# Macaron block on one core: weight transfers begun by SyncE, setup as a planned step on two engines, separate chunk lists for the two expert stages

### Which function is being tuned?

```python
# x: (16, 512, 128); 8 experts, hidden 256, two experts per token; 8 heads of 32; latent rank 64
def ffn(x):
    probs = softmax(x @ gate_w.T + gate_b)
    topk_vals, topk_idx = top_k(probs, 2)
    h = relu(einsum('bsd,edh->bseh', x, w1) + b1)
    expert_out = einsum('bseh,eho->bseo', h, w2) + b2
    return sum(take_along_axis(expert_out, topk_idx[..., None], 2) * topk_vals[..., None], 2)
def attn(x):
    q = x @ Wq.T;  kv = x @ Wkv_down.T;  k = kv @ Wk_up.T;  v = kv @ Wv_up.T
    return concat_heads(softmax(q k^T * 32 ** -0.5) v) @ Wo.T
x = x + 0.5 * ffn(layernorm(x))
x = x + attn(layernorm(x))
x = x + 0.5 * ffn(layernorm(x))
```

### Which lines change?

1. ScalarE begins only the two transfers of the gate. SyncE begins the others, in a new planned step `weights` placed behind the load of the first batch; the eight transfers of b1 become one.
2. The setup of TensorE, VectorE and ScalarE becomes a planned step `setup` behind the first batch's logits. ScalarE now makes the rounded copies (`up_T`, `wqkv_h`, `wo_T`, b2's high parts) and VectorE subtracts them.
3. GpSimd makes the identity and the ones first, with a semaphore of their own, and then the zeros and the other constants. The zeroing of the slots in memory is begun after the packed weights' store.
4. Stage A and stage C have chunk lists of their own; the sum of each is 16 batches, as before.
5. The wanted times and some costs that the planner assumes are replaced, so the order of every engine differs.

```diff
-CHUNKS = (1,1,2,3,3,3,2,1)
+A_CHUNKS, C_CHUNKS = (1, 1, 2, 3, 3, 3, 3), (3, 3, 3, 3, 2, 1, 1)
+CHUNKS = A_CHUNKS + C_CHUNKS
...
-PERIOD, FIRST_B = 37.27, 75.39
+PERIOD, FIRST_B = 37.85, 79.43
...
-LOAD_AHEAD, W_AHEAD = 89.62, -15.32
+LOAD_AHEAD, W_AHEAD = 119.34, -21.07
...
+    wanted["A", 0, "load", 0], wanted["A", 0, "weights", 0], wanted["A", 0, "setup", 0] = -1000.0, -999.0, -998.0
...
-    after(("A", 0, "pack", 0), ("A", 0, "top1", 0))
+    after(("A", 0, "weights", 0), ("A", 0, "load", 0), part=0)
+    after(("A", 0, "setup", 0), ("A", 0, "weights", 0), ("A", 0, "logits", 0))
+    for key in (("A", 0, "pack", 0), ("A", 0, "dh", 0), ("B", 0, "q", 0), ("A", 0, "top1", 0)):
+        after(key, ("A", 0, "setup", 0))
+    for k in range(2):
+        first_part(("A", 0, "blank", k), ("A", 0, "pack", 0))
...
+            def weights(at):                       # SyncE
+                sp.dma_start(pack[:, :, 0:HID], w1.rearrange("e p h -> p e h")).then_inc(experts_in, 16)
+                for dst, src in (
+                    (wq_raw, wq.rearrange("(g p) d -> p g d", p=P)), (wo_raw, wo),
...
+                sp.dma_start(b1_all, b1.rearrange("e h -> (e h)").partition_broadcast(P)).then_inc(experts_in, 16)
...
             act.dma_start(gate_bias[:], gate_b.partition_broadcast(P)).then_inc(gate_in, 16)
-            act.dma_start(pack[:, :, 0:HID], w1.rearrange("e p h -> p e h")).then_inc(experts_in, 16)
-            for e in range(EXPERTS):
-                act.dma_start(b1_all[e // 4][:, e % 4, :], b1[e].partition_broadcast(P)).then_inc(experts_in, 16)
-            for u in range(UNITS):
-                act.dma_start(pack[:, :, W2C + u * D:W2C + (u + 1) * D], w2[:, u * P:(u + 1) * P, :].rearrange("e p d -> p e d")
-                              ).then_inc(experts_in, 16)
...
+            def setup(at):                         # ScalarE
+                act.wait_ge(setup_pe, 3)
+                act.activation(up_T, psum[5][0:RANK, :], ACT.Copy).then_inc(setup_act, 1)
+                act.activation(wqkv_h[:, 0, :], psum[7][:, 0:HD], ACT.Copy).then_inc(setup_act, 1)
...
+            def setup(at):                         # VectorE
+                dve.wait_ge(consts_made, 1)
+                dve.wait_ge(setup_act, 3)
+                V_.tensor_tensor(wqkv_l[:, 0, :], psum[7][:, 0:HD], wqkv_h[:, 0, :].bitcast(F32), ALU.subtract).then_inc(setup_dve, 1)
...
+            def setup(at):                         # TensorE
+                before = order["PE"][:order["PE"].index(at.step)]
+                pe.wait_ge(a_done, max(counts["a_full", step] for step in before if step[2] in A_STEPS))
+                pe.wait_ge(d_done, max(counts["d_full", step] for step in before if step[2] in D_STEPS))
+                turn_attention()
+                sum_experts()
```

More of the change, by code:

```diff
@@ L18 @@
 GROUPS = HEADS // GROUP
-CHUNKS = (1,1,2,3,3,3,2,1)
-FIRST = tuple(sum(CHUNKS[:c]) for c in range(len(CHUNKS)))
-CHUNK_OF = tuple(c for c, m in enumerate(CHUNKS) for _ in range(m))
+A_CHUNKS, C_CHUNKS = (1, 1, 2, 3, 3, 3, 3), (3, 3, 3, 3, 2, 1, 1)
+CHUNKS = A_CHUNKS + C_CHUNKS
+CHUNKS_OF = {"A": range(len(A_CHUNKS)), "C": range(len(A_CHUNKS), len(CHUNKS))}
+FIRST = tuple(sum(CHUNKS[CHUNKS_OF[s][0]:c]) for s in "AC" for c in CHUNKS_OF[s])
+CHUNK_OF = {s: tuple(c for c in CHUNKS_OF[s] for _ in range(CHUNKS[c])) for s in "AC"}
 DENSE = {"A": 0, "C": len(CHUNKS) - 1}
@@ L37, in routed_chunks @@
 def routed_chunks(s):
-    return [c for c in range(len(CHUNKS)) if c != DENSE[s]]
+    return [c for c in CHUNKS_OF[s] if c != DENSE[s]]
 def n_quads(c):
@@ L146 @@
 PARTS = {
-    "norm": ((("DVE", 1.75), ("ACT", 0.45)), 0.0), "scaled": ((("DVE", 1.9),), 0.0),
+    "norm": ((("DVE", 2.0), ("ACT", 0.45)), 0.0), "scaled": ((("DVE", 2.5),), 0.0),
     "xT": ((("PE", 0.45), ("ACT", 0.48), ("DVE", 0.61)), 0.0), "xTf": ((("PE", 0.45), ("ACT", 0.48)), 0.0),
@@ L161 @@
     "y": ((("PE", 2.1), ("ACT", 0.48)), 0.0), "ystore": ((("SP", 0.48),), 4.2),
-    "gat": ((("POOL", 2.5),), 3.0), "comb": ((("DVE", 2.4),), 0.0), "store": ((("SP", 0.48),), 2.5),
+    "gat": ((("POOL", 2.5),), 3.0), "comb": ((("DVE", 3.5),), 0.0), "store": ((("SP", 0.48),), 2.5),
+    "weights": ((("SP", 6.0),), 6.0), "setup": ((("PE", 3.0), ("ACT", 3.0), ("DVE", 8.0)), 0.0),
     "blank": ((("SP", 0.48),), 8.0), "pack": ((("SP", 0.48),), 12.0), "dload": ((("SP", 0.48),), 12.0),
@@ L193, in all_steps @@
     wanted = {}
-    for b in range(sum(CHUNKS)):
+    for b in range(sum(A_CHUNKS)):
         wanted.update(wanted_attention(b))
     for s in "AC":
-        for c in range(len(CHUNKS)):
+        for c in CHUNKS_OF[s]:
             wanted.update(wanted_experts(s, c))
@@ L218, in then @@
             return "B", b - 1, name, k
-        if CHUNK_OF[b] == DENSE["A"]:
-            after(now("norm"), ("A", CHUNK_OF[b], "dy", EXPERTS - 1))
+        if CHUNK_OF["A"][b] == DENSE["A"]:
+            after(now("norm"), ("A", CHUNK_OF["A"][b], "dy", EXPERTS - 1))
         else:
@@ L268, in all_steps @@
     for s in "AC":
-        for b in range(sum(CHUNKS)):
-            c = CHUNK_OF[b]
+        for b in range(sum(A_CHUNKS)):
+            c = CHUNK_OF[s][b]
             if s == "A":
@@ L306, in all_steps @@
                 after((s, b, "store", 0), (s, b, "comb", 0))
-        for c, m in enumerate(CHUNKS):
+        for c in CHUNKS_OF[s]:
+            m = CHUNKS[c]
             steps[s, c, "top1", 0].takes.append("route")
@@ L322, in all_steps @@
             after((s, c, "rank2", 0), (s, c, "rank1", 0), (s, c, "gate", 0))
-            if c >= C_RING:
+            if c - C_RING in CHUNKS_OF[s]:
                 old = c - C_RING
                 after((s, c, "rank2", 0), *[(s, FIRST[old] + j, "comb", 0) for j in range(CHUNKS[old])])
-            after((s, c, "scat", 0), (s, c, "rank2", 0), *[(s, c - 1, "xload", q) for q in range(n_quads(c - 1) if c else 0)])
+            after((s, c, "scat", 0), (s, c, "rank2", 0), *[(s, c - 1, "xload", q) for q in range(n_quads(c - 1) if c > CHUNKS_OF[s][0] else 0)])
             if c == routed_chunks(s)[0]:
@@ L507, in assert_reuse @@
 def assert_reuse(order):
+    at_setup = {engine: order[engine].index(("A", 0, "setup", 0)) for engine in ("PE", "ACT", "DVE")}
+    for ring, engine in RELEASES.items():
+        names = D_STEPS if ring == "d" else A_STEPS
+        assert all(step in order[engine][:at_setup[engine]] for step in order["PE"][:at_setup["PE"]] if step[2] in names)
     at = {engine: {step: n for n, step in enumerate(order[engine])} for engine in ENGINES}
@@ L525, in assert_reuse @@
                 later(("B", b, following, n), ("B", b, name, k))
-    for c, m in enumerate(CHUNKS):
-        for s in "AC":
+    for s in "AC":
+        for c in CHUNKS_OF[s]:
+            m = CHUNKS[c]
             later((s, c, "top1", 0), *[(s, FIRST[c] + j, "logits", 0) for j in range(m)])
@@ L544, in assert_reuse @@
                 later(following, first)
-    for b in range(1, sum(CHUNKS)):
+    for b in range(1, sum(A_CHUNKS)):
         def now(name, k=0):
@@ L561, in assert_reuse @@
     for s in "AC":
-        for b in range(1, sum(CHUNKS)):
+        for b in range(1, sum(A_CHUNKS)):
             later((s, b, "norm", 0), (s, b - 1, "scaled", 0))
-        for c in range(1, len(CHUNKS)):
+        for c in CHUNKS_OF[s][1:]:
             later((s, FIRST[c], "logits", 0), (s, c - 1, "top1", 0), (s, c - 1, "gate", 0))
@@ L568, in assert_reuse @@
         later(new, old[:2] + ("rank2", 0), old[:2] + ("gate", 0))
-    groups = [("B", b, g) for b in range(sum(CHUNKS)) for g in range(GROUPS)]
+    groups = [("B", b, g) for b in range(sum(A_CHUNKS)) for g in range(GROUPS)]
     for (s, b, g), (_, b2, g2) in zip(groups, groups[1:]):
@@ L650, in macaron_kernel @@
     routed = [st[:2] for st in order["DVE"] if st[2] == "top1"]
-    first_steps = order["PE"][:order["PE"].index(("A", 0, "logits", 0)) + 1]
+    scaled_steps = [st for st in order["DVE"] if st[2] == "scaled"]
+    first_steps = order["PE"][:order["PE"].index(("A", 0, "setup", 0))]
     assert all(bank != GATE_BANK for step in first_steps for bank, _ in order["banks"][step])
@@ L719, in macaron_kernel @@
         hid = probs[:, TILES - 1, 0:DHG_RING, :]
-        b1_all = [Y[:, i, :, :, :].rearrange("p k n d -> p (k n d)").rearrange("p (e h) -> p e h", e=EXPERTS // 2)
-                  for i in range(2)]
+        b1_all = Y[:].rearrange("p i k n d -> p (i k n d)")
         wq_raw = o_n[:, 0, 0:GROUPS * D].rearrange("p (g d) -> p g d", g=GROUPS)
@@ L796, in scattered @@
         def scattered(s, b):
-            return 32 * TILES * len([old for old in range(b % XN_RING, b + 1, XN_RING) if CHUNK_OF[old] != DENSE[s]])
+            return 32 * TILES * len([old for old in range(b % XN_RING, b + 1, XN_RING) if CHUNK_OF[s][old] != DENSE[s]])
         def xn_place(s, b):
@@ L813, in macaron_kernel @@
         results = {(s, c): nc.dram_tensor(f"results_{s}{c}", (n_tiles(c) * P, D), F32).ap()
-                   for s in "AC" for c in range(len(CHUNKS))}
```

(64 more changed lines are left out.)

121 lines of the change are left out of this document (53 added, 68 removed).

### What does the profiler show before the change?

How to read it: one execution, slowest core, us unless ns; L and a number is a source line. 1 busy time by engine, 2 the same in 40 slices (tenths; PEclk the granted TensorE clock), 3 DMA queues, 4 the chain that set the end, 5 groups by cost and what they waited for, 6 DMA issues and landing times.

```text
span 1420.4 us, 26803 instructions
## 1 busy us (share of the span) xinstructions
PE 1260.7 (89%) x8995; PEld 840.4 (59%) x8995; DVE 905.6 (64%) x2454; ACT 648.6 (46%) x1297; POOL 796.3 (56%) x783
## 2 busy tenths in 40 slices
PE   2888798898999998998989899999998999997793
PEld 1575476575656764665755466566654566573583
DVE  3764658678388965774786747777757655554232
ACT  0224444544554645454534464556454555463230
POOL 1023646636666557676546567666577546756533
PEclk9988899899999999998999899999898999998797
DMA  9206461674435864335731464545221473572841
GB/s 310 91 16 192 127 210 63 188 212 151 120 103 169 265 188 151 118 108 152 226 112 35 126 198 148 172 147 173 76 71 33 123 210 120 179 242 85 306 138 49
DMA packets 173643, 209.58 MB, mean 148 GB/s; under 512 B 17402, under 2 KB 116418, under 8 KB 173508
## 3 DMA queue, kind: packets, MB, share of 16 engines
q1 hardware_dynamic: 152672, 172.79, 39.7%
q0 software_dynamic: 15360, 31.49, 7.5%
q10 hardware_dynamic: 5476, 3.59, 0.8%
HBM read 159.04 MB, written 48.76 MB: 146 GB/s over the span
## 4 chain that ended last, share of the span: by engine, by line
PE 51%; DVE 16%; POOL 13%; issue 8%; DMA 7%; ACT 2%; ACTq 1%; SPq 0%; POOLq 0%; DVEq 0%
PE psum L1445 44%; POOL pairs L949 6%; DVE neg_m L1400 4%; POOL Y L1000 4%; DMA Y<-results_C,posC 3%; PE psum L1666 3%; POOL slots_C L980 3%; DVE X L1384 3%; DMA slots_C<-xnC,posC 2%; PE psum L1544 2%; PE psum L1508 1%; DMA Y<-results_A,posA 1%; POOL slots_A L980 1%; DVE neg_hl L1409 1%; PE psum L1609 1%
## 5 line engine op out<-in xcount | busy, mean ns | idle before, releaser
L1400 DVE TENSOR_REDUCE neg_m<-psum 128x1 f32<-128x512 f32 x512 | 317.2, 682 | 151.3 <-PE psum L1445 144.0
L949 POOL TENSOR_TENSOR pairs<-probs 128x512 f32<-128x512 f32 x256 | 321.1, 1278 | 123.0 <-ACT probs L1069 117.8
L1445 PE MATMUL psum<-nat 32*128 32x512 f32 x2048 | 365.1, 652 | 8.1 <-ACT m_rows L1078 2.8
L1069 ACT ACTIVATE probs<-psum 128x512 f32<-128x512 f32 x512 | 264.5, 610 | 101.2 <-PE psum L1445 90.4
L980 POOL DMA_INDIRECT slots_A<-xnA,posA x120 | 119.3, 994 | 192.3 <-DVE posA L1368 82.9
L1445 PEld LDWEIGHTS psum<-nat 32*128 32x128 f32 x2048 | 148.2, 189 | 116.2 <-issue 37.5
L1445 PEld LDWEIGHTS psum<-xg_T,wt 128*128 128x128 f32 x1352 | 173.0, 202 | 47.1 <-issue 28.8
L1445 PE MATMUL psum<-xg_T,wt 128*128 128x128 f32 x1352 | 189.5, 290 | 7.6 <-DMA wt<-packed 7.1
L1000 POOL DMA_INDIRECT Y<-results_C,posC x120 | 115.6, 963 | 122.7 <-DMA Y<-results_C,posC 95.4
L980 POOL DMA_INDIRECT slots_C<-xnC,posC x120 | 117.5, 979 | 99.4 <-DMA slots_C<-xnC,posC 48.8
L1445 PEld LDWEIGHTS psum<-wt,hg 128*128 128x128 f32 x1352 | 170.8, 198 | 3.6
(11 more groups left out here) (189 smaller groups left out, 1628.1 us busy)
## 6 DMA issues: line engine op xcount, KB each, us to landing
wt<-packed SPq DMA_DIRECT2D x338, 320.0 KB
xs<-slots_A SPq DMA_DIRECT2D x37, 256.0 KB
results_A<-ys SPq DMA_DIRECT2D x37, 256.0 KB
xs<-slots_C SPq DMA_DIRECT2D x37, 256.0 KB
results_C<-ys SPq DMA_DIRECT2D x37, 256.0 KB
X<-in_L_attn_x_dram SPq DMA_DIRECT2D x16, 256.0 KB, 5.8
out_dram<-X SPq DMA_DIRECT2D x16, 256.0 KB
packed<-probs SPq DMA_DIRECT2D x1, 2560.0 KB, 8.1
```

The lines of the kernel that those rows point to most:

```text
L949: pool.tensor_tensor(pairs[:, kt // 2, j, :], probs[:, kt - 1, j, :], probs[:, kt, j, :], ALU.add).then_inc(S["p_added"], 1)
L1069: act.activation(probs[:, kt, j, :], at.banks()[j][:], ACT.Exp, scale=SCALE).then_inc(a_done, 1)
L1400: V_.tensor_reduce(neg_m[:, g, n, j:j + 1], at.banks()[j][:], AX.X, ALU.max, negate=True).then_inc(d_done, 1)
L1445: return nc.tensor.matmul(dst, w, m, start=start, stop=stop)
```

### How fast was the old version?

| what | value |
|---|---|
| time, median of three | 1413.15 us |
| the profiled execution: its own time, its span | 1422.18 us, 1420.4 us |
| TensorE matmul busy | 1260.7 us, 89% of the span |
| VectorE, GpSimd, ScalarE busy | 905.6, 796.3, 648.6 us |
| mean granted TensorE clock | 0.935 of full speed |
| moved by DMA | 209.58 MB, mean 148 GB/s |
| packed weights' transfers to tiles | 338 of 320 KB |

### What was expected?

TensorE was taken to bound the kernel, busy for 1260.7 of 1420.4 us. Sum: 1413 - 14 (start) - 15 (tiles) - 4 (tail) + 6 (new waits) = 1386 us, range 1368 to 1405 us.

### Did it help?

The kernel now needs 3.2% less time.

The changed kernel takes 1369.65 us, the median of four runs (1360.15 to 1375.72), beside 1413.6 us before (four runs, 1411.16 to 1418.61). The ratio is 0.9679, with a 95% interval of 0.9617 to 0.9741: faster by 44 us. The forecast was 1386 us, in a range of 1368 to 1405 us. One run of a kernel shown further down (old lists refitted, 1399.03 us) fell in a slower state with a lower granted clock; its ratio leaves that run out.

A forecast was written before the change was run, and what follows sets the result against it.

The forecast's parts named there:

- the new order can open new waits: 6 us back: Late in the kernel, with stage C starting on three batches at once and later: new waits cost 6 us.
- at the two ends: Whole kernel: TensorE, over 90% busy through most of the middle, has its idle time at the start and the end.
- The start: Beginning of the kernel: ScalarE free of most transfers, first dense product at about 29 us instead of 43.19, gaining 14 us.
- The tiles: Expert stages A and C: 14 of 338 tiles go, 1.22 us of TensorE each, 17 us, of which 15 us gained.
- a tenth of that meets idle time: Expert stages: of 17 us of TensorE work left out, a tenth saves no time, leaving 15 us.
- The tail: End of the kernel: last routed chunk has one batch instead of two, about half its gathers left, gaining 4 us.
- waiting for stored tiles: Last 81 us: TensorE is idle for 26 us while gathers wait for tiles to be stored.
- The strongest way to slower: Stage C's first chunk waits for three batches, work piles up, 40 us more idle TensorE at the end: 1420 us.

The follow-up runs named there:

- old lists refitted: New start and new assumed costs with the chunk lists of before, wanted times fitted anew to them; 1389.67 us, ratio 0.9755 to the kernel before.

### Why the forecast held its range, and which steps of it missed

The forecast was 1386 us: 14 us for an earlier start, 15 us for 14 tiles fewer, 4 us for a smaller last routed chunk, and 6 us given back to new waits of the new order. The kernel took 1369.65 us. The direction held, and the range, from 1368 us, held by under 2 us. That it did is in part luck: the tiles and the start were put too high, and the gain that made up for them had been forecast as a loss.

**The main cause is the order of the work: the planner's new numbers, set to the new chunk lists.** With the new start, both new lists and their stage shifts, but the other wanted times and the costs of before, the kernel took 1410.33 us; with the new numbers it took 1369.65 us. The ratios to before are 0.9951 and 0.9679, so the numbers are worth 2.7%, about 39 us. TensorE runs the same 8853 matmuls in both, its busy time differs by 6 us, and its idle time falls from 170.8 us to 129.7 us. The kernel of 1410.33 us mixes numbers of two fits, so the 39 us are what this mixture costs against the whole set, and not the difference of two good plans. The forecast gave the new order 6 us the other way. That is the first step that failed, the term "the new order can open new waits: 6 us back", in its sign.

**Where the idle time lies.** The forecast put TensorE's idle time "at the two ends". Before the change it was 30.4 us in the first 75 us, 34.7 us in the last 120 us and 94.7 us in the middle, so more than half of it was where the forecast looked for nothing. The change took 7.5, 12.9 and 9.7 us away there, in this order. Among the kernels that were run the middle varies most, from 61.9 to 134.7 us.

**The start: 14 us forecast, 9.5 us measured.** Taking ScalarE's long list of transfers away from the start does most of what was said: the dense products came at 32.92 us instead of 43.19 us, forecast at 29 us. With the start alone changed the kernel took 1407.45 us, 0.67% less. A wait of 7.09 us on TensorE wasn't foreseen: VectorE had the second batch's norm ahead of the first batch's logits in its list, and stood idle for 7.53 us before that norm, until the second batch's load, queued behind all the weights, landed at 17.2 us. How much of the 4 us between 32.92 and 29 us this wait makes, no run shows. The Trainium skill's page "DMA: Bandwidth & Descriptors", section "Issuing engines are not separate DMA queues", says that transfers run on the same 16 DMA engines whichever engine begins them, and that beginning them on several engines saves only the sequencer's time, which it calls usually small beside the transfer. The first part agrees with the trace: in the first 60 us 14.24 MB moved at a mean of 237 GB/s both before and after. The time was not small here: beginning 20 transfers held ScalarE from 0.83 to 19.90 us, ahead of its part in the first norm.

**The tiles: 15 us forecast.** The busy time was read rightly: the three TensorE groups of the tiles fell by 21.9 us for 17 us forecast, 17.1 us of it by the lower count. The step from busy time to time failed, "a tenth of that meets idle time". With both new lists and the numbers of before TensorE's busy time fell by 12 us against the kernel with only the new start (1254.7 to 1242.9), and its idle time rose by 28 us in the profiled executions; the median didn't fall (1407.45 to 1410.33 us). One new list at a time, with seven tiles fewer, took 1449.7 us (stage A's) and 1446.96 us (stage C's). A kernel with all 338 tiles, a last routed chunk of one batch and wanted times fitted to its lists took 1342.42 us, the fastest of all. One with 324 tiles, a last routed chunk of two batches and fitted times took 1420.42 us. Fewer tiles alone are neither enough nor needed.

**The tail: 4 us forecast.** TensorE's idle time in the last 120 us fell from 34.7 us to 21.8 us, 12.9 us. That gathers of the last routed chunk are left behind the last product was read rightly: from TensorE's last matmul to the end it was 21.7 us before and 9.1 us after, and GpSimd sends two gathers per 4 us there. What holds them was read wrongly: the forecast had them waiting for stored tiles, and by the profile every long wait of GpSimd in the last 81 us of before, 44.1 us in 16 waits, ends when an earlier gather lands. The kernel's own code has a pair of gathers wait for an earlier pair. The term was put three times too small, 4 us for 12.9 us. But the lists don't bring this by themselves: with both new lists and the numbers of before these 120 us held 40.1 us of idle time. Two fits of the wanted times to the old lists had 36.4 and 33.9 us there. Two fits with a last routed chunk of one batch had 23.8 and 19.1 us, and a fit with a last routed chunk of two batches but a new list had 26.8 us.

**What numbers and lists are worth apart.** The old lists, with wanted times found anew under the new costs, took 1389.67 us (ratio 0.9755), and 1405.68 us (0.9935) in a second fit. The new lists took 1353.03 us (0.953) in the same way, well below the change itself. By the ratios refitting brings the old lists between nothing and 25 us beyond the new start (0.9933), and the new lists 60 us beyond the same lists with the numbers of before (0.9951). The best kernels have both a new list and a fit. How much of the measured 44 us the new lists make isn't shown: the better fit of the old lists, 0.9755 [0.9691, 0.982], overlaps the change, 0.9679 [0.9617, 0.9741].

**What stays open.** Two fits of the same lists differed by 16 us, and by 25 us in the ratios, so the time of a single fit is known no better than that, and all lists but the old ones and those of the change were fitted once. Wanted times and assumed costs weren't changed one without the other. And why the middle of the kernel, between the first 75 and the last 120 us, has 61.9 us of idle time in the fastest kernel and 115.5 us in the one with 324 tiles and a last routed chunk of two batches isn't settled. The strongest way to slower, 40 us more of idle TensorE in the tail through a pile of stage C's work, is not what the change shows. The kernel with only the new start and stage C's new list did idle 40 us more than before in the middle (134.7 us), but only 9 us more in the last 120 us (43.7 us).

### What carries over to other kernels?

Where the order of every engine comes from a planner, a structural change (a list of chunks, a count of tiles) can't be priced by its busy time alone: the order has to be fitted to it. Here the fitted numbers were worth 39 us for the same instructions, and one new list with wanted times not made for it cost 40 us. So compare structures only after fitting each of them in the same way, with more than one fit, and read the idle time of the bound engine by stretches (start, middle, last 120 us) rather than its busy share. At the end of the kernel, look for the stretch in which the bound engine has no instruction left, and leave the slow chain of small transfers less to do there.

### What did the runs show of the hardware?

The same 8995 matmuls were busy for 1260.7 us before, 1254.7 us with the new start, 1256.4 and 1247.6 us with two fits of the old lists, and 1233.0 us in the fastest kernel, which has all tiles and a last routed chunk of one batch. The mean granted clocks were 0.935, 0.944, 0.941, 0.948 and 0.962 of full speed. So equal work was shorter where more of the clock was granted: of the 83 us between the spans of the first and the last (1420.4 and 1337.1 us), 27.7 us are busy time of the same instructions.

In these five the clock rose as TensorE's idle time fell, from 160 to 104 us. That less idle time brings the higher clock isn't shown. Two kernels with 8924 matmuls go the other way: 192 us of idle time with a clock of 0.921, and 201 us with 0.932. And the changed kernel alone, in one and the same order, was granted 0.933 in its longest run (1375.72 us) and 0.952 in its shortest (1360.15 us).

The Trainium skill's page "Perfetto Trace Analysis", section "Identifying the Most-Contended Engine", says that a matmul busy share is no good measure of how near TensorE is to its limit, as pipelined matmuls look smaller in the trace. No run here tests that reason. What the runs show is that the busy time of equal work differed by 2.2% between busy shares of 89 and 92%.

GpSimd's gathers of the last chunk went out two at a time: each held GpSimd for about 0.95 us, the second of a pair landed about 2.5 us after it began (2.54 and 2.46 us), and two went out per 4 us. That pace is the kernel's, which lets a pair go only when an earlier one has landed; no run let them go faster.
